# Layer 1's values and projection folded, layer 2's label bias through TensorE, layer 3's softmax division on VectorE

**Trace summary.** One profiled execution on the slowest core, in us unless ns is written; L12 is line 12 of the kernel. 1 busy time (PEld: TensorE's weight loads), 2 busy tenths in 40 slices (PEclk: granted clock), 3 DMA queues, 4 the chain that ended last, 5 costly groups with the idle time before them and its releaser, 6 DMA issues. The chain is left out here.

```text
span 3357.7 us, 49365 instructions
## 1 busy us (share of the span) xinstructions
PE 2875.2 (86%) x20152; PEld 2057.6 (61%) x20152; DVE 2014.4 (60%) x2444; ACT 1408.3 (42%) x2065; POOL 1341.3 (40%) x947
## 2 busy tenths in 40 slices
PE   4899999968999999978887886788888888888888
PEld 3566666657777777745554554465666666666666
DVE  5666777633455545368888887455555555555553
ACT  1233333324444444444555552444444444444443
POOL 1355455524443333322222223544444444444442
PEclk8899999979999999989999897799999999999999
DMA  5000000010000000010001000000000000000000
GB/s 199 10 0 0 0 0 0 0 47 1 1 0 0 0 0 0 1 58 23 23 23 34 23 23 26 1 7 7 7 7 7 7 7 11 10 7 7 7 7 13
DMA packets 17026, 50.98 MB, mean 15 GB/s; under 512 B 1489, under 2 KB 7505, under 8 KB 16593
## 3 DMA queue, kind: packets, MB, share of 16 engines
q1 hardware_dynamic: 16848, 48.45, 4.1%
HBM read 40.05 MB, written 8.39 MB: 14 GB/s over the span
## 5 line engine op out<-in xcount | busy, mean ns | idle before, releaser
L551 POOL TENSOR_TENSOR l_h_low<-l_h,l_h_high 128x512 fp32r<-128x512 f32 x256 | 374.9, 1472 | 342.5 <-ACT l_h_high L546 342.4
L1755 POOL TENSOR_TENSOR l_h_low<-l_h,l_h_high 128x512 fp32r<-128x512 f32 x128 | 178.3, 1393 | 434.1 <-ACT l_h_high L1699 434.1
L544 ACT ACTIVATE l_h<-l_psh,bias_columns 128x512 f32<-128x512 f32 x256 | 175.7, 686 | 324.2 <-PE l_psh L466 323.4
L1325 POOL TENSOR_TENSOR l_scores<-l_scores,l_sums 128x640 f32<-128x640 f32 x64 | 85.8, 1341 | 452.1 <-DVE l_sums L1416 452.1
L466 PE MATMUL l_psag<-l_m_high,l_fc_high 128*128 128x512 f32 x512 | 241.7, 472 | 0.5 <-DVE l_m_low L505 0.5
L466 PE MATMUL l_pso<-l_h_high,l_w_high 128*128 128x512 f32 x512 | 228.7, 447 | 0.0
L466 PE MATMUL l_psh<-l_m_high,l_w_high 128*128 128x512 f32 x512 | 210.2, 411 | 14.5 <-issue 8.1
L466 PE MATMUL l_psag<-l_m_high,l_fc_low 128*128 128x512 f32 x512 | 210.3, 411 | 0.0
L466 PE MATMUL l_pso<-l_h_low,l_w_high 128*128 128x512 f32 x512 | 203.5, 397 | 0.0
L466 PE MATMUL l_psh<-l_m_high,l_w_low 128*128 128x512 f32 x512 | 203.5, 397 | 0.0
L466 PE MATMUL l_pso<-l_h_high,l_w_low 128*128 128x512 f32 x512 | 203.1, 397 | 0.0
(11 more groups left out here) (317 smaller groups left out, 7301.9 us busy)
## 6 DMA issues: line engine op xcount, KB each, us to landing
l_adj<-in_adj SPq DMA_DIRECT2D x16, 880.0 KB, 4.6
x_all<-in_x SPq DMA_DIRECT2D x16, 512.0 KB, 3.6
out_x<-x_all SPq DMA_DIRECT2D x16, 512.0 KB, 2.6
weights_a<-in_L_cond_W SPq DMA_DIRECT2D x2, 1024.0 KB, 16.5
l_w<-in_L_cond_mlp_w SPq DMA_DIRECT2D x2, 1024.0 KB, 6.3
weights_a<-in_L_cond_w_fc SPq DMA_DIRECT2D x1, 2048.0 KB, 7.4
x_all<-in_L_cond_Wm SPq DMA_DIRECT2D x1, 1536.0 KB, 7.3
x_all<-in_L_cond_film_w SPq DMA_DIRECT2D x2, 512.0 KB, 9.2
```

Source lines behind the costliest of these rows:

```text
L544: self.nc.scalar.activation(self.h[:, b], self.ps_h[:, j % 2], self.func, bias=self.b1[:, j:j + 1]).then_inc(self.act.sem, 1)
L551: self.nc.gpsimd.tensor_tensor(self.h_low[:, b], self.h[:, b], self.h_high[:, b], ALU.subtract).then_inc(self.low.sem, 1)
L1325: nc.gpsimd.tensor_tensor(a, a, r, ALU.mult).then_inc(g_pn.sem, 1)
L1755: nc.gpsimd.tensor_tensor(hidden_low[:, j % 2], hidden[:, j % 2], hidden_high[:, j % 2], ALU.subtract).then_inc(f_low.sem, 1)
```

**Timings so far.**

| what | before |
|---|---|
| median of 3 runs | 3355.94 us (3353.7 to 3363.01) |
| profiled execution, its own time | 3359.46 us |
| its span | 3357.7 us |
| TensorE busy | 2875.2 us, 86% of the span |
| VectorE busy | 2014.4 us, 60% |
| ScalarE busy | 1408.3 us, 42% |
| GpSimd busy | 1341.3 us, 40% |
| mean granted TensorE clock | 0.935 |

**Reference program.**

```python
# layer 1: one head, scores over the 64 tokens of a sequence
V = h @ v_w + v_b
attn = softmax(einsum('bnd,bmd->bnm', Q, K) * D ** (-0.5))
x = x_in + (einsum('bnm,bmd->bnd', attn, V) @ proj_w + proj_b)

# layer 2: graph attention, 2 directions, 16 heads, 20 keys; L = 11 labels
cond = A.sum(-1)
vb = A @ w_bias + b_bias
aff = where(cond[:, :, None, :] > 0, einsum('bnhd,bmhd->bnhm', qh, kh) / sqrt(dh), NEG) + vb[:, :, None, :]
w = softmax(aff)

# layer 3: 16 heads over 64 tokens
attn = softmax(einsum('bhqd,bhkd->bhqk', q, k) / sqrt(hd))
```

**Change tried.** Layer 1: the product of v_w and proj_w, and that of proj_w and the value bias, are made once at the start of the layer. The values are then made with the folded weights, and the attention's output goes straight into the residual; the projection of each group is gone. Scores are made for each sequence by itself, two sequences side by side, so that score tiles are 128x256 in place of 128x512 and no mask is added. Two transposes take the place of four.

Layer 2: the label bias (with NEG where there is no edge) is cut into a high and a low part once a group, and TensorE adds both to the scores in PSUM by products with the unit matrix. VectorE no longer multiplies by `keep` nor adds the bias, and takes the maximum and the difference from PSUM. The step `biased` goes from VectorE to ScalarE. The order of the steps within the slots is new, and is given for each engine.

Layer 3: VectorE multiplies the probabilities by the inverted sums, where GpSimd did, and the steps of each engine have a new order. Layer 0's and layer 1's tables are written in the new form; layer 0's order is as it was.

```diff
-                for p in range(NP):
-                    c = slice(p * P, (p + 1) * P)
-                    for k in range(KT):
-                        last = nc.tensor.matmul(ps_a[:, c], q[:, k, c], k_[:, k, c], start=(k == 0), stop=(k == KT - 1))
+                for c in range(2):
+                    for b in range(2):
+                        for k in range(KT):
+                            for h in range(2):
+                                tok, at = ((2 * c + h) * 2 + b) * S, (2 * c + b) * S
+                                last = nc.tensor.matmul(ps_a[h * S:(h + 1) * S, at:at + S], q[:, k, tok:tok + S], k_[:, k, tok:tok + S],
+                                                        start=(k == 0), stop=(k == KT - 1))
...
-                for p in range(NP):
-                    last = nc.tensor.transpose(ps_a[:, p * P:(p + 1) * P], sc[:, p], K["ident"])
+                for c in range(2):
+                    last = nc.tensor.transpose(ps_a[:, c * P:(c + 1) * P], sc[:, 2 * c:2 * c + 2].rearrange("p a m -> p (a m)"), K["ident"])
...
-                for p in range(NP):
-                    for t in range(KT):
-                        last = nc.tensor.matmul(ps_f[:, t, p * P:(p + 1) * P], vt[:, p, t * P:(t + 1) * P], pt[:, p], start=True, stop=True)
+                for t in range(KT):
+                    for p in range(NP):
+                        for b in range(2):
+                            rows, at, h = slice(b * S, (b + 1) * S), (t * NP + p) * S, p % 2
+                            last = nc.tensor.matmul(ps_f[:, b, at:at + S], vt[rows, p, t * P:(t + 1) * P], pt[rows, p // 2, h * S:(h + 1) * S],
+                                                    start=True, stop=True)
...
-            def out_project(pe, n, w):
-                pe.wait_ge(s_o.sem, s_o.after(n))
+            def fold_projection(pe):
+
                 for t in range(KT):
-                    last = product(ps_f[:, t], K["l1_wo"], h_in[:, w], t)
-                last.then_inc(s_pm.sem, 1)
-
-            steps = {"qk": queries_keys, "v": values, "scores": scores, "transposes": transposes, "attend": attend, "proj": out_project,
+                    for k in range(KT):
+                        last = nc.tensor.matmul(ps_h[:, 0, t * D:(t + 1) * D], K["l1_wvT"][:, k, t * P:(t + 1) * P], K["l1_wo"][:, k], start=(k == 0), stop=(k == KT - 1))
...
+            fold_projection(pe)
+            steps = {"qk": queries_keys, "v": values, "scores": scores, "transposes": transposes, "attend": attend,
...
-                mask = K["block_mask"].unsqueeze(1).broadcast_to([P, NP, P])
-                ps = ps_a.rearrange("p (a n) -> p a n", n=P)
-                nc.vector.scalar_tensor_tensor(sc[:], ps, SCALE, mask, ALU.mult, ALU.add).then_inc(s_sc.sem, 1)
-                v.wait_ge(s_sc.sem, s_sc.after(n))
-                nc.vector.reduce_max(mx[:], sc[:], AX.X).then_inc(s_mx.sem, 1)
+                ps = ps_a[:, 0:NP * S].rearrange("p (a n) -> p a n", n=S)
+                nc.vector.reduce_max(mx[:], ps, AX.X).then_inc(s_mx.sem, 1)
                 v.wait_ge(s_mx.sem, s_mx.after(n))
-                nc.vector.tensor_tensor(sc[:], sc[:], mx[:].unsqueeze(2).broadcast_to([P, NP, P]), ALU.subtract).then_inc(s_sub.sem, 1)
+                nc.vector.tensor_tensor(sc[:], ps, mx[:].unsqueeze(2).broadcast_to([P, NP, S]), ALU.subtract).then_inc(s_sub.sem, 1)
...
             def attended(v, n, w):
 
                 v.wait_ge(s_om.sem, s_om.after(n))
-                b0 = V["L1_cond_v_b"]
+                s_ffo.wait(v, n, -2)
+                by_batch = lambda a: a.rearrange("p (a b s) -> p b a s", b=2, s=S)
                 for t in range(KT):
-                    last = nc.vector.tensor_scalar(h_in[:, w, t], ps_f[:, t], bias[:, b0 + t:b0 + t + 1], None, ALU.add)
-                last.then_inc(s_o.sem, 1)
-
-            def projected(v, n, w):
-                v.wait_ge(s_pm.sem, s_pm.after(n))
-                s_ffo.wait(v, n, -2)
-                b0 = V["L1_cond_proj_b"]
-                for t in range(KT):
-                    last = nc.vector.scalar_tensor_tensor(x1[:, w, t], ps_f[:, t], bias[:, b0 + t:b0 + t + 1], x_all[:, n, t], ALU.add, ALU.add)
+                    for b in range(2):
+                        a = ps_f[:, b, t * NP * S:(t + 1) * NP * S].rearrange("p (a s) -> p a s", s=S)
+                        last = nc.vector.scalar_tensor_tensor(by_batch(x1[:, w, t])[:, b], a, proj_bias[:, t:t + 1], by_batch(x_all[:, n, t])[:, b], ALU.add, ALU.add)
                 last.then_inc(s_x1.sem, 1)
...
+L2_LAG = dict(scores=0, exp=0, softmax_a=0, softmax_b=1, normalise=1, probs_t=2, attend=2, outputs=3)
...
+    dve={0: "softmax_b row_sum row softmax_a self outputs", 1: "softmax_b softmax_a outputs", 2: "outputs keep softmax_b softmax_a",
+        3: "labels softmax_b softmax_a bias_low outputs"},
...
+                pe.wait_ge(g_llow.sem, g_llow.after(n))
+                g_sub.wait(pe, n, p - 1)
+                by_head = lambda r: ps_s[:, r].rearrange("p (h d m) -> p h d m", d=DIRS, m=PAD)
+                for r in range(2):
+                    for part in (lbias_high, lbias_low):
+                        both = part[:, u, p].rearrange("p (d m) -> p d m", m=NGT).unsqueeze(1).broadcast_to([P, H // 2, DIRS, NGT])
+                        nc.tensor.matmul(by_head(r)[..., 0:NGT], unit[:], both, start=(part is lbias_high), stop=False)
...
-                                                        start=True, stop=True)
+                                                        start=False, stop=(d, t) == (DIRS - 1, KT - 1))
...
+                elif step == "biased":
+                    act.wait_ge(g_sf.sem, g_sf.after(n))
+                    g_x.wait(act, n, -NP - 1)
+                    for t in range(KT):
+                        last = nc.scalar.activation(sf[:, w, t], sfk[:, t], ACT.Identity, bias=ob[:, t:t + 1])
+                    last.then_inc(g_sfb.sem, 1)
...
+                elif step == "bias_low":
+                    v.wait_ge(g_lhigh.sem, g_lhigh.after(n))
+                    nc.vector.tensor_tensor(lb_low, lb, lb_high, ALU.subtract).then_inc(g_llow.sem, 1)
...
-                a = sc[:, p % 2, :, :, 0:NGT]
-                spread = lambda t: t[:, u, p].rearrange("p (d m) -> p d m", m=NGT).unsqueeze(1).broadcast_to([P, H, DIRS, NGT])
-                nc.vector.tensor_tensor(a, by_head(ps_s[:]), spread(keep), ALU.mult).then_inc(g_a0.sem, 1)
-                v.wait_ge(g_a0.sem, g_a0.after(n, p))
-                nc.vector.tensor_tensor(a, a, spread(lbias), ALU.add).then_inc(g_a1.sem, 1)
-                v.wait_ge(g_a1.sem, g_a1.after(n, p))
-                flat = sc[:, p % 2].rearrange("p h d m -> p (h d) m")[:, :, 0:NGT]
-                nc.vector.reduce_max(mx[:, p % 2], flat, AX.X).then_inc(g_mx.sem, 1)
+                flat = lambda a: a[..., 0:NGT]
+                scores = flat(ps_s[:].rearrange("p r (c m) -> p (r c) m", m=PAD))
+                nc.vector.reduce_max(mx[:, p % 2], scores, AX.X).then_inc(g_mx.sem, 1)
                 v.wait_ge(g_mx.sem, g_mx.after(n, p))
-                nc.vector.tensor_tensor(flat, flat, mx[:, p % 2].unsqueeze(2).broadcast_to([P, DIRS * H, NGT]), ALU.subtract).then_inc(g_sub.sem, 1)
-
-            def softmax_b(n, p):
+                most = mx[:, p % 2].unsqueeze(2).broadcast_to([P, DIRS * H, NGT])
+                nc.vector.tensor_tensor(flat(sc[:, p % 2].rearrange("p h d m -> p (h d) m")), scores, most, ALU.subtract).then_inc(g_sub.sem, 1)
...
-    ("v", dict(pe=4, dve=5)), ("kb0", dict(pool=5, dve=4)), ("s0", dict(pe=6, dve=6)), ("kb1", dict(pool=6)),
-    ("exp0", dict(act=7)), ("kb2", dict(pool=8)), ("sum0", dict(dve=8, pool=8)), ("s1", dict(pe=8, dve=8)),
-    ("exp1", dict(act=9)), ("t0", dict(pe=10, act=10)), ("s2", dict(pe=10, dve=10)), ("kb3", dict(pool=10)), ("sum1", dict(dve=9, pool=10)), ("pv0", dict(pe=11, act=11)),
-    ("exp2", dict(act=11)), ("t1", dict(pe=12, act=12)), ("s3", dict(pe=12, dve=12)), ("sum2", dict(dve=12, pool=12)), ("pv1", dict(pe=13, act=13)),
...
-]
+L3_ORDER = dict(
+    pe={0: "perm0 qk2 perm1", 1: "qk3", 3: "perm2", 4: "perm3 v", 6: "s0", 8: "s1", 10: "s2", 11: "t0 pv0", 14: "t1 s3 pv1 t2 norm1.variance",
+        15: "pv2", 16: "t3", 17: "norm1.spread pv3", 18: "proj", 21: "norm2.variance", 22: "norm2.spread", 23: "qk0 qk1"},
+    act={0: "qk2", 2: "qk3", 3: "norm1.square", 7: "exp0", 9: "exp1 t0", 12: "exp2", 13: "pv0 t1 pv1", 14: "exp3 t2", 16: "pv2", 17: "t3 pv3",
+        19: "norm2.square", 22: "qk0", 23: "m_high qk1"},
+    pool={0: "perm0 perm1", 4: "perm2 perm3", 5: "kb0 kb1", 6: "kb2 low0", 11: "low1 kb3 low2 norm1.sum", 14: "low3 norm1.invert", 17: "norm2.sum",
+        20: "norm2.invert"},
+    dve={1: "perm0 perm1", 2: "perm2 perm3", 3: "kb0", 6: "v s0", 7: "s1", 9: "sum0", 11: "sum1 s2", 13: "sum2 s3 sum3", 16: "norm1.guard",
+        17: "norm1.apply", 18: "proj", 21: "norm2.guard", 22: "norm2.apply", 23: "m_low"},
+    early="qk0 qk1")
...
```

(121 more changed lines are left out.)

147 lines of the change are left out of this document (53 added, 94 removed).

**Predicted.** TensorE was taken to bound layers 1 and 3, and VectorE layer 2 until TensorE takes over. Savings of 65 + 77 + 43 = 185 us off 3356 gave 3171 us, range 3105 to 3245.

**After the run.** The kernel now needs 9.3% less time.

The changed kernel took 3046.07 us (median of 4 runs, 3043.4 to 3049.05) against 3359.48 us before; the ratio is 0.9069, 95% interval 0.9049 to 0.9088.

A forecast was written before the change was run, and what follows sets the result against it.

The forecast's parts named there:

- the projection removed from a full TensorE: Layer 1: dropping the output projection's matmuls saves 58 us, as TensorE has no slack to hide them; layer net 65 us.
- Scores and transposes together: Layer 1: half the transposes and smaller score blocks should save some 12 us more, an estimate.
- The fold of the weights at the start of the layer: Layer 1: folding the weights costs about 5 us once.
- VectorE sheds 10 us a group and TensorE takes over: Layer 2: VectorE falls from about 32 to about 22 us a group, TensorE then leads; 77 us saved over 16 groups.
- The first term: Layer 2: a group before the change was put at 36.3 us, the layer at 585 us.
- The second: Layer 2: a group after the change should take about 31.5 us, 4.8 less.
- the bias products: Layer 2: four added bias matmuls a pair on TensorE cost about 2.5 us, beside 28.5 us busy a group.
- The subtract: Layer 2: VectorE's subtract, 1.38 us, would now read PSUM as the 0.79 us keep multiply did.
- relief of GpSimd gives 2 to 3 us of a group put at 83 us: Layer 3: GpSimd loses 1.90 us a pair, VectorE gains about 1.3; shorter TensorE waits save 43 us in all.
- The way to a slower end: Scores wait for the previous subtract, division queues on VectorE: layer 2 groups 38 us, layer 3 groups +7 us, near 3430 us; slower 0.03.

**Why the prediction was wrong.**

The direction was right in all three layers, and each was sized too small: 185 us were forecast, 313 measured. By layer 65, 77 and 43 us were forecast, and 78, 117.5 and 119.8 us came.

**Main cause of the measured gain.** Layers 2 and 3 gave three quarters of it (237 of 316 us of span), because TensorE's long waits ended there. In layer 2 its idle time a group fell from 7.5 to 0.5 us, in layer 3 from 8.2 to 3.8 us, and with the long waits gone its granted clock rose to 1.00 from 0.91 and 0.94. What ended the waits differs. In layer 2 it was mainly the masking taken off VectorE: with that, one smaller step moved to ScalarE and the old order of the steps, the layer took 531.5 us against 626.9 before and 509.4 with the whole change. In layer 3 it was the new order of the steps: with that alone, GpSimd still dividing, the layer took 1185.6 us against 1292.7 and 1172.9.

**Layer 1, the projection removed from a full TensorE: the mechanism was right, the size a little low (65 forecast, 78 measured).** The projection's products were put at 58 us. Its 39 products, eight to a group, were busy 17.5 us, so 3.6 us a group, and 58 us in 16 groups. The smaller score blocks were busy 1.2 us a group (5.8 us for 160 products, 32 to a group) where the whole ones took 1.9 us (9.7 us for 80, 16 to a group). The products of probabilities and values stayed at 2.0 us. A group went from 41.3 to 36.6 us, by the output writes; 4.7 us times 16 is 75 us. The transposes were busy 0.6 us a group before (3.0 us for 20, four to a group) and 0.4 us after (2.3 us for 12, two to a group), so projection, scores and transposes make 4.6 of the 4.7 us. Scores and transposes together are 16 us of the layer where 12 were forecast. The fold of the weights at the start of the layer was put at 5 us: the first score products came 29.1 us after layer 0's last write of `x_all` where they had come 26.4 us after it, so it cost under 3 us.

**Layer 2, VectorE sheds 10 us a group and TensorE takes over: the mechanism was right, two terms were mis-sized (77 forecast, 117.5 measured).** VectorE's share came as forecast: busy 33.4 us a group before and 22.9 us after (300.90 and 205.71 us in nine) where 32 and 22 were expected. The first term is the group before: it was put at 36.3 us, with the layer's length estimated as 585 us where it was 626.9; the conversions of `l_adj` show 37.5 us. The second is the group after, which was put at 31.5 us, from 28.5 us of TensorE work at a clock of 0.90 plus 2.5 us for the bias products, and some idle time. It took 30.3 us. Each of the two is 1.2 us a group, 19 us in 16 groups. The busy time did not grow by the bias products, since the clock went to 1.00. With VectorE still masking in the new order TensorE was busy 29.5 us a group at 0.95, about 28.1 us of work at full clock by an estimate; against 29.7 us at 1.00 with the products, these cost about 1.6 us a group. By their starts in the trace it is more: from the first of the four products of a pair to the score products behind them pass 0.78 us (1561.14 to 1561.92 us), which is 3.1 us a group. The forecast's 2.5 us lies between.

One number of layer 2 came out by luck. The subtract was forecast to fall from 1.38 to 0.79 us because it reads PSUM, and it took 0.83 us. But the 1.38 us was a mean of two cases. With both sources in SBUF the subtract took 0.82 or 0.83 us in 29 of 38 times between 1500 and 1850 us; the other nine, one in each group, ran beside a long operation of GpSimd and took up to 3.29 us. With VectorE still masking in the new order the subtract still reads SBUF, and none of 40 took more than 0.92 us; there the bias add met the long operation instead and took 2.35 us once a group, in place of 1.32 or 0.83 us. So the cost was that of a collision, which the forecast did not see, and not that of reading SBUF.

**Layer 3, relief of GpSimd gives 2 to 3 us of a group put at 83 us: this is the step that failed (43 forecast, 119.8 measured).** It was sized by the division alone, and the group is 75.2 us by the output writes. That term was right by itself: with VectorE dividing in the old order the layer gained 40 us. The new order was in the diff and was named as uncertain, but no gain was put on it; its only part in the sum was a risk. By itself it gave 107 us, and the two together 119.8, so most of what the move gives is given by the order as well. Before, TensorE waited for three things in each group: the first norm's sum on GpSimd (3.6 us), the scaled scores (2.5 us) and the low part of the hidden values (2.6 us). All three are GpSimd's, and each stood in the trace's waits, 80 us in 750; the forecast named the scaled scores and what queued behind them on GpSimd, and not the norm's sum. With the new order alone, GpSimd still dividing, no wait of TensorE is longer than 1.1 us.

Of the new order, the earlier place of the first norm's chain is worth 34 us when it alone is moved, and putting its square and sum late again in the changed kernel costs 25 us. The remaining 73 us come from the other places together; which of them was not tried one by one. Moving one step shifts waits to the next: with only the norm moved, the wait for the scaled scores grew from 22.1 to 44.5 us in about ten groups.

**The term that the sum lacked in both layers is the clock after a wait.** In the kernel before, in layer 2, TensorE waits 5.3 us for VectorE. The timeline row of the product that ends the wait, and windows of 2.5 us around it (stretch, length, busy time of TensorE, its weight loads, VectorE, ScalarE and GpSimd, granted clock, then DMA share and GB/s):

```profile
...
1545.81 2.08 PE L1166 MATMUL l_psf<-l_nonzero,ones 128*128 128x512 f32 x2 [5.32 <-DVE l_nonzero L1357]
...
1540.00:1542.50 2.50, 0.48 (x28) 0.32 (x20) 2.46 (x4) 1.48 (x3) 0.00 (x0) 1.00 0.00 0
...
1542.50:1545.00 2.50, 0.00 (x0) 0.00 (x0) 2.36 (x7) 0.00 (x0) 0.00 (x0) 0.75 0.61 180
...
1545.00:1547.50 2.50, 1.69 (x2) 0.50 (x2) 2.46 (x4) 0.76 (x1) 1.59 (x1) 0.50 0.43 180
...
1547.50:1550.00 2.50, 2.50 (x39) 2.02 (x39) 2.40 (x5) 1.59 (x2) 0.00 (x0) 0.50 0.00 0
...
1550.00:1552.50 2.50, 2.50 (x9) 1.54 (x8) 2.47 (x4) 1.21 (x3) 0.00 (x0) 0.88 0.04 7
...
```

The clock is 1.00 as the wait begins, and falls to 0.50, the level of 1.2 GHz, in it; the work behind the wait then runs at 0.50 until after 1550 us, nearly 5 us after the wait has ended. So this wait costs its own length, and then half the speed for nearly 5 us. The Trainium skill's page "TensorE: Matmul & The Clock Gate", section "What's actually happening", says it as "the default state is throttled, and activity releases the throttle"; the trace agrees, with 1.00 as the wait begins, 0.50 at its end, and 0.88 in the stretch from 1550 us on, where TensorE is busy throughout.

In layer 3 the steady rows give what this is worth: of the 7.5 us that a group lost, 4.4 us were idle time and 3.1 us the same work done faster at 1.00 in place of 0.94. 3.1 us times 16 is 50 us, more than the whole forecast for the layer. With the division moved in the old order, the idle time fell by only 0.3 us a group and the busy time by 2.3 us, with the clock from 0.94 to 0.98: shorter waits of nearly the same sum. That the clock follows the waits is read from these rows; no run changed a wait and nothing else.

**The way to a slower end did not come.** The fear was that scores waiting for the whole subtract of the pair before would stall TensorE. In the steady part of layer 2 after the change no wait of the score products stands among TensorE's waits; all its idle time there is 0.5 us a group, and a group takes 30.3 us where this way would have had 38. Nor did VectorE's division delay the rest in layer 3: VectorE is busy 66% there (447.93 of 677 us).

**What to carry to other kernels.**

List the waits of the engine that bounds each stage before sizing a change, and ask of each one whether the diff moves the step that ends it: a reordering alone was worth 107 us here, against 40 us for the move of an operation between engines. Price a long wait of TensorE at its length plus the slower work behind it. Take the time of a group from a repeated instruction, not from an estimated length of the layer.

**What the runs showed of the hardware that was not expected.**

Waits shorter than the longest ones bring the clock down as well. Before the change, in layer 3, TensorE waited 2.46 us for GpSimd's scaled scores, up to 2725.24 us; the windows from its start on (stretch, length, busy times of the engines, granted clock, DMA share, GB/s):

```profile
...
2722.50:2725.00 2.50, 0.28 (x2) 0.00 (x0) 1.29 (x2) 1.98 (x2) 2.50 (x2) 0.96 0.00 0
...
2725.00:2727.50 2.50, 2.26 (x12) 1.88 (x16) 1.57 (x3) 0.26 (x1) 2.50 (x4) 0.50 0.03 7
...
2727.50:2730.00 2.50, 2.50 (x22) 1.52 (x14) 1.20 (x1) 1.27 (x2) 2.50 (x2) 0.86 0.00 0
...
```

The clock was at 0.50 in the 2.5 us behind it. After the change, with no wait over 1.1 us, it stayed at 1.00 over 677 us of the layer.

A VectorE operation with two sources in SBUF can take four times as long while GpSimd works. Two of the subtracts in layer 2 before, and the GpSimd operation that ran beside the second (start us, us):

```profile
...
1558.13 0.82 DVE L1409 TENSOR_TENSOR l_scores<-l_scores,l_max 128x640 f32<-128x640 f32 x1
...
1567.99 3.29 DVE L1409 TENSOR_TENSOR l_scores<-l_scores,l_max 128x640 f32<-128x640 f32 x1
...
1566.38 4.22 POOL L1319 TENSOR_TENSOR l_adj<-l_adj,constants 128x1760 f32<-128x1760 f32 x1
...
```

The first took 0.82 us, with GpSimd idle, and the second 3.29 us, ending 0.68 us after the 4.22 us of GpSimd's product. In the changed kernel, where the subtract reads the scores from PSUM, one began beside a GpSimd operation too:

```profile
...
1551.25 0.82 DVE L1416 TENSOR_TENSOR l_scores<-l_pss,l_max 128x640 f32<-128x640 f32 x1
...
1550.62 1.27 POOL L1344 TENSOR_TENSOR l_scores<-l_scores,l_sums 128x640 f32<-128x640 f32 x1 [8.59 <-DVE l_sums L1423]
...
```

It took 0.82 us. The mean of the subtract before, 1383 ns over 22 of them, hid the two cases. The Trainium skill's page "SBUF — State Buffer", section "SBUF: two separate sides", says that a port pair shared by VectorE and GpSimd goes to the one that starts first, for its whole instruction, and that on VectorE's side operations with two inputs in SBUF are among those that ask for it. The trace agrees: the 2.61 us that GpSimd's product still had to run, and the 0.82 us of the subtract alone, make 3.43 us where 3.29 were measured. With the masking left on VectorE in the new order it was the bias add, also with two sources in SBUF, that began beside this product: 2.35 us in place of 1.32 us. No run here changed GpSimd's work to test it.
